# Relational attention by (tile, node block) visits: one-hot queries, graph-only one-hots made in the GCN stage, block sums kept in PSUM

## The chip, the core and the metric

The kernel runs on one core of one Trainium2 chip. The metric is the device time of one execution in microseconds; the times below are those of three runs. The program uses all five engines of the core: PE (matmuls), DVE and ACT (vector and scalar passes), POOL (here mostly the issuer of gathers) and SP (DMA queue), with semaphores set by hand.

## What is computed

Four graph layers run one after the other on N = 6250 nodes of 128 features and E = 100000 edges sorted by `dst`, each followed by a residual and a layer norm: two rounds of GAT, a GCN, a relational attention, and a gated layer. The change concerns the third:

```python
delta_t = (timestamps[dst] - edge_time) / (jnp.abs(time_coeff) + 1e-09)
time_mask = jax.nn.sigmoid(delta_t)[:, None]
rel_emb = rel_table[edge_type] * time_mask
src_emb = x[src]
weight_input = jnp.concatenate([src_emb, rel_emb, time_mask], axis=-1)
h = jax.nn.relu(weight_input @ W1 + b1)
dynamic_weights = jax.nn.sigmoid(h @ W2 + b2)
message = src_emb * rel_emb * dynamic_weights
q = (x[dst] @ Wq + bq).reshape(-1, NUM_HEADS, HEAD_DIM)
k = (message @ Wk + bk).reshape(-1, NUM_HEADS, HEAD_DIM)
v = (message @ Wv + bv).reshape(-1, NUM_HEADS, HEAD_DIM)
scores = (q * k).sum(-1) / HEAD_DIM ** 0.5
# softmax of scores over the edges of each dst, then
out = jax.ops.segment_sum(v * attn[..., None], dst, num_segments=N)
```

`timestamps` is `node_vec` (one number per node), `edge_time` is `edge_weight`, and `dst` is drawn as 6250 u^2, so the low nodes have many edges.

## The kernel before

Edges are cut into 784 tiles of 128 (an edge on each partition), four tiles make a group (196 groups, GE = 512 edges), and nodes are cut into 49 blocks of 128. A *visit* is a pair (group, block) in which the group has edges; there are 244. Tables of the visits (`blk_row`, `grp_row`, `slot_row`) are made in the first phase and lie in SBUF; an engine reads an entry into a register (`value_load`, which the trace shows as TENSOR_LOAD, FUSED_REGOPS and SEQ_ASSERT).

The GCN edge stage is `sum_edges`. POOL gathers the source rows of a group with four indirect DMAs (L558), 14 slots ahead; SP announces landed groups (L586); for each visit DVE makes the weighted one-hot of the destinations (L1404), PE multiplies it with the rows (four matmuls, L1439, after loading group and slot into registers, L613 and L616, and waiting at L1436 and L1437), and DVE adds the result to the block in `acc` (L1415).

The relational layer has these stages. `table_nodes("reln", ...)` writes per node `rel_tab` (x and x W1a + b1) and `q_tab` (query, query times key bias, node time). `rel_scores` goes over the groups, four slots ahead: POOL gathers `q_tab` rows by dst and `rel_tab` rows by src (L1715, L1717), eight indirect DMAs a group, and DVE makes the one-hot of the edge type (L1767), PE multiplies it with the relation table (L1848, L1849); DVE makes the time mask, the gate's logits and the messages (L1798), PE transposes these (L1856), ACT copies them (L1910), PE makes keys and values (L1864, L1868), DVE the scores, and ACT stores the values to `edge_v`. `segment_softmax` turns the scores to rows of 128 lanes (16 chunks of 8 heads, 6272 long), scans a maximum forward and backward (L948) over cuts where dst changes (L953, L954), subtracts and takes the exponential. `edge_sums("rel_e", ...)` goes over the 244 visits: DVE makes a one-hot of the destinations (L1068) and the weighted values (L1074), PE multiplies the four tiles into one PSUM bank (L1141), ACT copies it (L1113), POOL adds it to `acc` and `zrel` (L1033, L1034). Here group numbers are loaded by SP and ACT and block numbers by POOL, none by PE.

The order on each engine is the order of the code; loops are unrolled four times (RING).

## Time and profile before

| | us |
|---|---|
| three runs | 7642.58, 7649.85, 7660.61 |
| median | 7649.85 |
| span of the profiled execution (first to last instruction) | 7624.5 |
| busy in the span: POOL / DVE / PE / ACT | 4850.5 / 4255.8 / 4204.7 / 1225.5 |

The profiled execution is given by its span alone; the median of the runs is 25.4 us above it. The stretches of the first group of rows below are the GCN edge stage (2606 to 3596 us of the span), the score stage (3738 to 5738), the relational softmax (to 5901) and the relational sums (to 6273). How to read the rows below: in a table of stretches the columns are the stretch, its length, the busy time and count of records of PE, PE's weight load, DVE, ACT and POOL, the granted clock of PE as a share of 2.4 GHz, the DMA share and GB/s. A row of waits has who waited, for whom, us in total, times and the longest. A timeline row has start, duration, engine, line, instruction and in brackets the idle time before it with what ended it. A row by line has the count, shortest/median/longest duration in ns and the first and last start. A matmul of f32 shows as two records, one of bf16 as one. "PEldq" is PE's sequencer.

### The profile page before, as it was taken

The page shows a single profiled execution, that of the slowest core. Times are in us where ns is not written, and L with a number is a line of the kernel's source. Part 1 is how long each engine was busy: PE and PEld are TensorE (multiplying, and loading weights), DVE is VectorE, ACT ScalarE, POOL GpSimd, SP SyncE. Part 2 cuts the span into 40 slices and gives each one's busy share as a digit, 9 for nine tenths or more (in the row PEclk, how much of TensorE's full clock was granted, in tenths as well). Part 3 has the DMA queues.
Part 4 walks back from the last instruction along what each step waited for, and adds up shares of the span by engine and source line. Part 5 has one row for each costly group of instructions (what it writes and reads, how often), then busy time and mean ns, then how long its engine had stood idle before and what let it go on. Part 6 is the DMA issues. An engine that isn't in the chain of part 4 may idle for free. (4 is left out here: it accounts for less than half of the span.)

```text
span 7624.5 us, 128926 instructions
## 1 busy us (share of the span) xinstructions
PE 4204.7 (55%) x26049; PEld 3367.4 (44%) x26050; DVE 4255.8 (56%) x12325; ACT 1225.5 (16%) x2743; POOL 4850.5 (64%) x5209
## 2 busy tenths in 40 slices
PE   3651666661666244554466666666661773445555
PEld 2551655551655234444244444444441662334442
DVE  4992677992667523334655555555555994222335
ACT  1660001670000000000011111111110331000001
POOL 0775774675776277776277777777770761777760
PEclk7555777555688555555666666666665996555557
DMA  3873332783332122221354444444443651222210
GB/s 103 237 221 90 97 96 60 215 238 105 99 96 71 35 53 53 53 53 44 96 120 120 119 120 120 118 119 120 119 117 42 176 155 31 53 53 53 53 47 17
DMA packets 602429, 759.95 MB, mean 100 GB/s; under 512 B 278925, under 2 KB 354218, under 8 KB 601658
## 3 DMA queue, kind: packets, MB, share of 16 engines
q0 software_dynamic: 163360, 365.67, 18.7%
q1 hardware_dynamic: 354350, 239.63, 12.1%
q10 hardware_dynamic: 84672, 154.18, 6.3%
q14 instruction: 37, 0.30, 0.0%
q8 instruction: 10, 0.16, 0.0%
HBM read 625.93 MB, written 132.66 MB: 99 GB/s over the span
## 5 line engine op out<-in xcount | busy, mean ns | idle before, releaser
L558 POOL DMA_INDIRECT e_values<-gat_tab,src_slot x784 | 827.4, 1055 | 323.8 <-issue 237.7
L558 POOL DMA_INDIRECT gcn_e_rows<-gcn_tab,src_slot x784 | 742.0, 946 | 412.1 <-issue 235.2
L558 POOL DMA_INDIRECT ggn_e_rows<-ggn_tab,src_slot x784 | 740.5, 944 | 399.9 <-issue 234.4
L1141 PE MATMUL e_pso<-e_wv,e_oh 128*128 128x131 f32 x3904 | 770.2, 358 | 382.5 <-DVE e_wv L1074 284.9
L684 POOL DMA_INDIRECT g_stash<-gat_tab,src_slot x784 | 765.9, 977 | 242.6 <-issue 238.3
L1717 POOL DMA_INDIRECT s_rows<-rel_tab,src_slot x784 | 755.9, 964 | 239.0 <-issue 207.3
L1715 POOL DMA_INDIRECT s_qrows<-q_tab,s_dst_slot x784 | 739.8, 944 | 241.4 <-issue 238.5
L1141 PEld LDWEIGHTS e_pso<-e_wv,e_oh 128*128 128x128 f32 x3904 | 669.8, 256 | 483.2 <-ACT e_wv L1106 284.5
L1439 PE MATMUL ggn_e_pso<-ggn_e_rows,ggn_e_oh 128*128 x1952 | 491.4, 431 | 501.0 <-SPq L586 481.2
L1439 PE MATMUL gcn_e_pso<-gcn_e_rows,gcn_e_oh 128*128 x1952 | 484.6, 426 | 509.3 <-SPq L586 485.9
L1439 PEld LDWEIGHTS ggn_e_pso<-ggn_e_rows,ggn_e_oh 128*128 128x128 f32 x1952 | 423.3, 320 | 569.0 <-issue 569.0
L1439 PEld LDWEIGHTS gcn_e_pso<-gcn_e_rows,gcn_e_oh 128*128 128x128 f32 x1952 | 417.3, 316 | 576.5 <-issue 576.5
L834 PE MATMUL g_psc<-g_parts,g_oh 128*128 128x52 bf16 x9408 | 477.9, 222 | 301.6 <-ACT g_oh L710 147.1
L834 PEld LDWEIGHTS g_psc<-g_parts,g_oh 128*128 128x128 bf16 x9408 | 424.9, 121 | 354.7 <-issue 251.0
L1068 DVE TENSOR_TENSOR e_oh<-iota,dst_tab 128x512 f32<-128x512 f32 x488 | 338.4, 693 | 322.4 <-issue 277.2
L1769 DVE TENSOR_TENSOR s_dt<-s_qrows,w_g 128x4 f32<-128x4 f32 x196 | 32.0, 163 | 841.5 <-DMA s_rows<-rel_tab,src_slot 841.5
L1856 PE MATMUL s_pst<-ident,s_msg 128*128 128x128 f32 x784 | 210.8, 422 | 509.4 <-DVE s_msg L1798 509.4
L1864 PE MATMUL s_psk<-w_kv,s_msgT 128*128 128x128 f32 x1568 | 405.3, 440 | 145.7 <-ACT s_msgT L1910 145.7
L1415 DVE TENSOR_TENSOR acc<-acc,ggn_e_pso 128x128 f32 x244 | 70.2, 288 | 699.8 <-PE ggn_e_pso L1439 699.8
L1864 PEld LDWEIGHTS s_psk<-w_kv,s_msgT 128*128 128x128 f32 x1568 | 348.3, 327 | 222.0 <-issue 165.8
L1415 DVE TENSOR_TENSOR acc<-acc,gcn_e_pso 128x128 f32 x244 | 70.3, 288 | 647.6 <-PE gcn_e_pso L1439 647.2
L1856 PEld LDWEIGHTS s_pst<-ident,s_msg 128*128 128x128 f32 x784 | 134.0, 208 | 551.4 <-DVE s_msg L1798 551.4
(373 smaller groups left out, 8344.8 us busy)
## 6 DMA issues: line engine op xcount, KB each, us to landing
g_lo_rows<-lo_rows ACTq DMA_DIRECT2D x392, 256.0 KB
rel_e_values<-edge_v SPq DMA_DIRECT2D x244, 256.0 KB, 2.7
edge_v<-g_stash SPq DMA_DIRECT2D x196, 256.0 KB
e_values<-edge_v SPq DMA_DIRECT2D x196, 256.0 KB, 2.7
edge_v<-s_vs ACTq DMA_DIRECT2D x196, 256.0 KB
s_trow<-type_rows SPq DMA_DIRECT2D x196, 128.0 KB, 3.2
src_slot<-src_g SPq DMA_DIRECT2D x980, 2.0 KB, 1.7
g_stash<-gat_tab,src_slot POOLq DMA_INDIRECT x784
```

What stands on the lines that cost most here:

```text
L558: pool.indirect_dma_start(rows[:, k, t, :], None, tab[:, :], bass.IndirectOffsetOnAxis(ap=src_slot[:, k, t:t + 1], axis=0)).then_inc(s_row ...
L684: pool.indirect_dma_start(stash[:, k, t, :], None, gat_tab[l][:, :], bass.IndirectOffsetOnAxis(ap=src_slot[:, k, t:t + 1], axis=0)).then_i ...
L834: m = nc.tensor.matmul(ps_c[k % 2][:, a * GT + t, 0:NBP], oh[:, k, a * GE + t * P:a * GE + (t + 1) * P], part[:, a, n, :], start=(n == 0), ...
L1068: v_.tensor_tensor(oh[:, h, :, :], iota[:, :].unsqueeze(1).to_broadcast([P, GT, P]), dst_tab[:, bass.ds(v * GT, GT)].unsqueeze(2).to_broad ...
L1141: m = nc.tensor.matmul(ps_o[h][:, 0:D + cols], oh[:, h, t, :], wv[:, h, t, :], start=(t == 0), stop=(t == GT - 1))
L1415: v_.tensor_tensor(ab, ab, ps_o[k % 2][:, 0:D], ALU.add).then_inc(s_acc, 1)
L1439: m = nc.tensor.matmul(ps_o[k % 2][:, 0:D], oh[:, k % 2, t, :], rows[:, bass.ds(slot, 1), t, :].rearrange("p o d -> p (o d)"), start=(t == ...
L1715: pool.indirect_dma_start(qrows[:, k, t, :], None, q_tab[:, :], bass.IndirectOffsetOnAxis(ap=dst_slot[:, k, t:t + 1], axis=0)).then_inc(s_ ...
L1717: pool.indirect_dma_start(rows[:, k, t, :], None, rel_tab[:, :], bass.IndirectOffsetOnAxis(ap=src_slot[:, k, t:t + 1], axis=0)).then_inc(s ...
L1769: v.tensor_tensor(dt[:, s % 2, :], qrows[:, s, :, D + HEADS:QW].rearrange("p t o -> p (t o)"), w_g[:, bass.ds(g * GT, GT)], ALU.subtract). ...
L1856: n = nc.tensor.transpose(ps_t[:, T[t]], msg[:, t, :], ident[:, :])
L1864: n = mm(ps_k[:, t, :], msgT[:, T[t]], w_kv[:, 0, :], start=True, stop=True)
```

## The change

A new unit takes the place of the group in the relational layer: a *tile visit*, a pair (tile, block) in which the tile has edges. There are VT = 784 + 48 = 832, cut into 208 steps of four.

- `gcn_edges` replaces `sum_edges` for the GCN. In front of its edge loop it loads the edges as tiles on 112 partitions (ACT's queue) and makes by matmuls with one-hots (`table`, 56 f32 matmuls of 416 columns, and 56 of 257) what each tile visit needs: block (`blkv_row`), PSUM bank (`bank_row`), destination in the block (`drel_v`), source (`src_v`), edge weight, and rows for the one-hots and for the softmax's dst, which ACT stores to DRAM. Into each of the first 208 visits of the edge loop it puts a `static` part: ACT brings the digits of dst and type broadcast to all partitions, DVE makes two bf16 one-hots of 512 columns, ACT stores them to `oh_dram` (256 KB a step), and PE multiplies the dst one-hots with the node times of each tile's block, whose number it loads into a register. The sigmoid of the time difference is then taken once for all (`tm_v`).
- `rel_give` keeps the queries in SBUF as three bf16 parts (in `acc` and `tmp`) in place of `q_tab`.
- `rel_scores` goes over 208 steps: POOL gathers only `rel_tab` rows, SP brings the two one-hots, PE makes the queries as one-hot times the three parts of the block (12 bf16 matmuls and four register loads a step), adds the key bias by a matmul, ACT scales the relation rows by the time mask and copies the queries.
- `segment_softmax` works on 832 tiles, loads the second dst after the transposes, subtracts the maximum before turning back and takes the exponential part by part.
- `rel_sums` replaces `edge_sums` there: each tile visit is one matmul that adds into the PSUM bank of its block; bank and block are loaded into registers by PE for each; ACT takes a block's bank out when its last visit is done.

The diff, cut to its core:

```diff
+                        for t in range(TC):
+                            v.tensor_scalar(OH[:, t, :], viota[0:TP, :], ends[:, 0, t:t + 1], None, ALU.is_gt).then_inc(s_c, 1)
...
+                        for t in range(TC):
+                            v.scalar_tensor_tensor(OH[:, t, :], viota[0:TP, :], ends[:, 1, t:t + 1], OH[:, t, :], ALU.is_le, ALU.mult).then_inc(s_OH, 1)
...
+                        def front(n, k):
+                            for t in range(GT):
+                                col_ = bass.ds(n * GT + t, 1)
+                                i = v.tensor_scalar(oh[:, k % 2, t, :], iota[:, :], dst_tab[:, col_], w_tab[:, col_], ALU.is_equal, ALU.mult)
+                            i.then_inc(s_oh, 1)
+
+                        def back(n, k):
+                            b = dve.value_load(blk_row[0:1, bass.ds(n, 1)], min_val=0, max_val=BLOCKS - 1)
+                            dve.wait_ge(s_acc, n + 2)
+                            dve.wait_ge(s_o, n + 1 + RING)
+                            ab = acc[:, bass.ds(b * D, D)]
+                            v.tensor_tensor(ab, ab, ps_o[k % 2][:, 0:D], ALU.add).then_inc(s_acc, 1)
+
+                        def body(n, k):
+                            front(n + 1, k + 1)
+                            back(n, k)
+
+                        def static(i, k):
+                            n = i * RING + k
+                            dve.wait_ge(s_dig[k], i * 32 + 32)
+                            if not isinstance(i, int):
+                                dve.wait_ge(s_ost[k], i * 16)
+                                dve.wait_ge(s_nv, i * RING + (k + 1 - RING))
+                            v.tensor_scalar(oh2[:, k, 0:GE], dig[:, k, 0:GE], pid[:, 0:1], None, ALU.is_equal)
+                            v.tensor_scalar(oh2[:, k, GE:2 * GE], dig[:, k, GE:2 * GE], pid[:, 1:2], None, ALU.is_equal).then_inc(s_ohr, 1)
+
+                        front(0, 0)
+                        for k in range(RING):
+                            body(k, k)
+                            static(0, k)
...
+                        def table(n, left):
+                            for h in range(2):
+                                for t in range(TC):
+                                    m = mm(ps_v[n % 2][:, h, 0:HV], left(t), OH[:, t, h * HV:(h + 1) * HV], start=(t == 0), stop=(t == TC - 1))
+                            m.then_inc(s_tab, 1)
...
+                        table(0, lambda t: ids_t[:, t, 2 * P:2 * P + 1].to_broadcast([TP, P]))
+                        table(1, lambda t: ids_t[:, t, 0:P])
+                        for k in range(RC):
+                            if k >= 2:
+                                pe.wait_ge(s_rwc, k - 1)
+                            for t in range(TC):
+                                m = mm(ps_r[k % 2][0:VR, 0:2 * P + 1], OH[:, t, k * VR:(k + 1) * VR], ids_t[:, t, :], start=(t == 0), stop=(t == TC - 1))
+                            m.then_inc(s_rw, 1)
...
+                        def static(i, k):
+                            n = i * RING + k
+                            pe.wait_ge(s_ohr, n + 1)
+                            if not isinstance(i, int) or k >= 2:
+                                pe.wait_ge(s_nvc, i * RING + (k - 1))
+                            for t in range(GT):
+                                b = pe.value_load(blkv_row[0:1, bass.ds(n * GT + t, 1)], min_val=0, max_val=BLOCKS - 1)
+                                m = mm(ps_n[k % 2][:, t, :], oh2[:, k, t * P:(t + 1) * P], nvp[:, bass.ds(b, 1), :].rearrange("p o n -> p (o n)"),
+                                       start=True, stop=True)
+                            m.then_inc(s_nv, 1)
+
+                        for k in range(RING):
+                            body(k, k)
+                            static(0, k)
+                        with pe.Fori(1, ITERS // RING) as i:
+                            for k in range(RING):
+                                body(i * RING + k, k)
+                                static(i, k)
...
+                        def gather(r, k):
+                            pool.wait_ge(s_idx[k], r * 16 + 16)
+                            pool.sem_inc(s_turn, 1)
+                            for t in range(GT):
+                                pool.indirect_dma_start(rows[:, k, t, :], None, rel_tab[:, :],
+                                                        bass.IndirectOffsetOnAxis(ap=idx[:, k, t:t + 1], axis=0)).then_inc(s_row[k], 16)
...
+                        def queries(i, k, d):
+                            n, s, _ = at(i, k, d)
+                            if not isinstance(n, int) or n >= 1:
+                                pe.wait_ge(s_qe, n)
+                            for t in range(GT):
+                                b = pe.value_load(blkv_row[0:1, bass.ds(n * GT + t, 1)], min_val=0, max_val=BLOCKS - 1)
+                                for p_ in range(3):
+                                    m = mm(ps_q[:, t, :], oh[:, s, T[t]], q_parts[p_][:, bass.ds(b * D, D)], start=(p_ == 0), stop=(p_ == 2))
...
+                        def keys(i, k, d):
+                            n, _, _ = at(i, k, d)
+                            pe.wait_ge(s_mT, n + 1)
+                            if not isinstance(n, int) or n >= 1:
+                                pe.wait_ge(s_pq, n)
+                            mm(ps_k[:, :, :], ones3[:, :], bkp[:, :], start=True, stop=False)
                             for t in range(GT):
-                                n = mm(ps_k[:, t, :], msgT[:, T[t]], w_kv[:, 0, :], start=True, stop=True)
-                            n.then_inc(s_k, 1)
-                            pe.wait_ge(s_vs, g + 1)
+                                m = mm(ps_k[:, t, :], msgT[:, T[t]], w_kv[:, 0, :], start=False, stop=(t == GT - 1))
+                            m.then_inc(s_k, 1)
+                            if not isinstance(n, int) or n >= 1:
...
+                        def step(i, k):
+                            n = i * RING + k
+                            if not isinstance(i, int):
+                                dve.wait_ge(s_o, i * (RING * GT) + (k + 1 - RING) * GT)
+                            v.tensor_tensor(oh[:, k, :, :], iota[:, :].unsqueeze(1).to_broadcast([P, GT, P]),
+                                            drel_v[:, bass.ds(n * GT, GT)].unsqueeze(2).to_broadcast([P, GT, P]), ALU.is_equal)
+                            dve.wait_ge(s_val[k], i * 16 + 16)
+                            dve.wait_ge(s_we, n + 1)
+                            v.tensor_tensor(wv[:, k, :, 0:D].rearrange("p t (h d) -> p t h d", h=HEADS),
+                                            vr[:, k, :, :].rearrange("p t (h d) -> p t h d", h=HEADS),
...
+                        with pe.Fori(0, rounds) as i:
+                            for k in range(RING):
+                                n = i * RING + k
+                                pe.wait_ge(s_wv, n + 1)
+                                for t in range(GT):
+                                    b = pe.value_load(blkv_row[0:1, bass.ds(n * GT + t, 1)], min_val=0, max_val=BLOCKS - 1)
+                                    bank = pe.value_load(bank_row[0:1, bass.ds(n * GT + t, 1)], min_val=0, max_val=RING - 1)
+                                    pe.wait_ge(s_ev, b + 1)
+                                    nc.tensor.matmul(ps_b[:, bass.ds(bank, 1), 0:W].rearrange("p o d -> p (o d)"), oh[:, k, t, :], wv[:, k, t, :],
+                                                     start=False, stop=True, skip_group_check=True).then_inc(s_o, 1)
...
+                        for b in range(BLOCKS):
+                            n = act.value_load(ends_row[0:1, b:b + 1], min_val=1, max_val=VT)
+                            act.wait_ge(s_o, n)
+                            f(acc[:, b * D:(b + 1) * D], ps_b[:, b % RING, 0:D], ACT.Copy)
+                            f(zrel[:, b * HEADS:(b + 1) * HEADS], ps_b[:, b % RING, D:W], ACT.Copy).then_inc(s_tk, 1)
+                            act.wait_ge(s_tk, b + 1)
+                            f(ps_b[:, b % RING, 0:W], zero[:, :], ACT.Copy).then_inc(s_ev, 1)
```

What stands on PE in the GCN edge loop. A visit before (the next three matmuls follow in the same form):

```order
L613 TENSOR_LOAD grp_row
L613 ISA x2
L616 REGISTER_ALU
L616 TENSOR_LOAD slot_row
L616 ISA x2
L1435 REGISTER_ALU
L1436 REGISTER_ALU
L1439 ISA
L1439 MATMUL gcn_e_pso<-gcn_e_rows,gcn_e_oh 128x128
L1439 ISA
```

After it, the last matmul of a visit and the first of the four tiles of the static part (`vt_psr` is the PSUM tile of the node times):

```order
L1776 MATMUL gcn_pso<-gcn_rows,gcn_oh 128x128
L1786 ISA
L1786 TENSOR_LOAD blkv_row
L1786 ISA x2
L1787 ISA
L1787 MATMUL vt_psr<-vt_nv_pieces,tmp 128x3
L1786 ISA
L1786 TENSOR_LOAD blkv_row
```

Four register loads and four small matmuls have come between a visit's matmuls and the next visit's loads. On DVE in the same loop, the changed kernel has behind the add to `acc` (L1702) the two compares of the one-hots (L1714, L1715):

```order
L1698 TENSOR_LOAD blk_row
L1698 ISA x2
L1702 ISA
L1702 TENSOR_TENSOR acc<-acc,gcn_pso 128x128
L1714 TENSOR_SCALAR tmp<-tmp,vt_pid 128x512
L1715 TENSOR_SCALAR tmp<-tmp,vt_pid 128x512
L1694 TENSOR_SCALAR gcn_oh<-iota,dst_tab,w_tab 128x128 x4
```

Before, the add was followed by the next visit's one-hot at once. On PE in the relational sums, a step of four tiles before:

```order
L1133 ISA
L1138 REGISTER_ALU
L1141 MATMUL rel_e_pso<-rel_e_wv,rel_e_oh 128x136 x4
L1137 REGISTER_ALU
L1138 REGISTER_ALU
L1141 MATMUL rel_e_pso<-rel_e_wv,rel_e_oh 128x136 x4
```

and one tile visit of the changed kernel, a quarter of a step:

```order
L2361 ISA
L2361 TENSOR_LOAD blkv_row
L2361 ISA x2
L2362 REGISTER_ALU
L2362 TENSOR_LOAD bank_row
L2362 ISA x2
L2363 REGISTER_ALU
L2364 ISA
L2364 MATMUL r_psb<-r_wv,r_oh 128x136
```

The four matmuls of a step have moved apart, with two register loads ahead of each.

## Rows read from the trace of the kernel before

**Rows 1.** Stretches: GCN edges, scores, softmax, relational sums
```profile
2606.00:3596.00 990.00, 484.62 (x1952) 417.32 (x1952) 327.93 (x1220) 0.00 (x0) 742.03 (x784) 0.54 0.21 52
...
3738.00:5738.00 2000.00, 1327.08 (x5488) 949.18 (x5488) 1071.24 (x4707) 329.96 (x785) 1495.79 (x1569) 0.63 0.44 118
5738.00:5901.00 163.00, 22.31 (x110) 16.28 (x110) 95.35 (x42) 12.54 (x14) 0.00 (x0) 0.55 0.33 40
5901.00:6273.00 372.00, 285.80 (x1952) 244.43 (x1952) 363.88 (x490) 132.18 (x489) 274.88 (x488) 0.98 0.60 172
```

**Rows 2.** Waits in the GCN edge stage and the score stage
```profile
PE gcn_e_pso L1439 <- SPq L586: 485.9, 184, 14.8
...
DVE s_dt L1769 <- DMA s_rows<-rel_tab,src_slot: 841.5, 196, 9.5
```

**Rows 3.** Timeline of POOL, second gather of the GCN stage
```profile
2610.20 0.94 POOL L558 DMA_INDIRECT gcn_e_rows<-gcn_tab,src_slot  x1 [0.30 <-issue]
```

**Rows 4.** PE's sequencer in one visit of the GCN stage, by line
```profile
L613 PEldq TENSOR_LOAD <-grp_row x2: 301/302/303, 3541.5 to 3543.8; - x2
...
L616 PEldq TENSOR_LOAD <-slot_row x1: 306/306/306, 3542.3 to 3542.3; - x1
...
L1435 PEldq ALU_OP  x1: 32/32/32, 3542.9 to 3542.9; - x1
...
L1436 PEldq ALU_OP  x1: 32/32/32, 3543.0 to 3543.0; - x1
...
L1437 PEldq EVENT_SEMAPHORE  x1: 51/51/51, 3543.1 to 3543.1; - x1
...
L1439 PEldq FUSED_REGOPS  x4: 46/48/51, 3543.2 to 3543.6; - x4
```

**Rows 5.** Timeline of two GCN visits, the second pair back to back
```profile
2840.66 2.07 PE L1439 MATMUL gcn_e_pso<-gcn_e_rows,gcn_e_oh 128*128 x8 [3.01 <-SPq L586]
...
2842.89 0.29 DVE L1415 TENSOR_TENSOR acc<-acc,gcn_e_pso 128x128 f32 x1 [3.77 <-PE gcn_e_pso L1439]
...
3541.01 2.07 PE L1439 MATMUL gcn_e_pso<-gcn_e_rows,gcn_e_oh 128*128 x8 [2.89 <-SPq L586]
3543.32 1.72 PE L1439 MATMUL gcn_e_pso<-gcn_e_rows,gcn_e_oh 128*128 x8 [0.24 <-issue]
```

**Rows 6.** Timeline of the score stage, parts of one group
```profile
4706.73 0.60 ACT L1910 ACTIVATE s_msgT<-s_pst 128x512 f32<-128x512 f32 x1 [3.28 <-PE s_pst L1856]
...
4707.46 2.07 PE L1864 MATMUL s_psk<-w_kv,s_msgT 128*128 128x128 f32 x8 [0.76 <-ACT s_msgT L1910]
...
4709.32 1.92 PE L1868 MATMUL s_psv<-w_kv,s_msgT 128*128 128x128 f32 x8
...
4711.03 0.42 PE L1848 MATMUL s_psr<-rel_hm,s_oh 128*128 128x256 bf16 x1
...
4714.48 1.13 DVE L1798 SCALAR_TENSOR_TENSOR s_msg<-s_psr,s_gc,s_rows 128x128 f32<-128x128 f32 x4
...
4715.52 0.35 DVE L1767 TENSOR_SCALAR s_oh<-s_trow,s_tid 128x512 bf16<-128x512 bf16 x1
```

**Rows 7.** Score stage: a PE wait by line, then the timeline
```profile
L1846 PEldq EVENT_SEMAPHORE  x1: 51/51/51, 4717.7 to 4717.7; - x1
...
4719.40 1.92 PE L1868 MATMUL s_psv<-w_kv,s_msgT 128*128 128x128 f32 x8
```

**Rows 8.** Timeline of the relational softmax on DVE
```profile
5794.05 6.70 DVE L953 TENSOR_TENSOR acc<-rel_sm_dst,rel_sm_dst_before 128x6273 f32<-128x6273 int32 x1 [54.78 <-DMA rel_sm_dst_before<-dst_flat]
5800.78 3.43 DVE L954 TENSOR_SCALAR acc<-acc 128x6273 f32<-128x6273 f32 x1
5804.24 13.22 DVE L948 TENSOR_TENSOR_SCAN rel_sm_dst_before<-acc,tmp 128x6272 f32<-128x6272 f32 x1
```

**Rows 9.** Costliest DVE groups of the relational sums
```profile
L1074 DVE TENSOR_TENSOR rel_e_wv<-rel_e_values,rel_e_wv 128x512 f32<-128x512 f32 x244 | 228.1, 935 | 1.3 <-ACT rel_e_wv L1106 1.3
L1068 DVE TENSOR_TENSOR rel_e_oh<-iota,dst_tab 128x512 f32<-128x512 f32 x244 | 166.8, 684 | 0.0
```

More of the change, by code:

```diff
@@ L58 @@
 TYPES = 64
+TP = 112
+TC = TILES // TP
+VT = TILES + BLOCKS - 1
+ITERS = VT // GT
+HV = VT // 2
+VR = 104
+RC = VT // VR
+WIDTH = P * TC
 class Count:
@@ L470, in _ @@
                     v.memset(eps_c[:, :], EPS)
-                    dve.wait_ge(s_ld, NL + 32)
+                    v.memset(ones3[:, :], 1.0)
+                    link(v.tensor_scalar(hi_i[:, 0, :], dst_g[:, :], 7, None, ALU.arith_shift_right))
+                    link(v.tensor_scalar(hi_i[:, 1, :], src_g[:, :], 7, None, ALU.arith_shift_right))
+                    v.tensor_copy(hi_g[:, 0, :], hi_i[:, 0, :])
+                    v.tensor_copy(hi_g[:, 1, :], hi_i[:, 1, :])
+                    dve.wait_ge(s_ld, NL + 32)
+                    left = b_k
+                    for i in range(3):
+                        link(v.tensor_copy(bk_piece[:, i, :], left[:, :]))
+                        if i < 2:
+                            link(v.tensor_tensor(bk_rest[:, :], left[:, :], bk_piece[:, i, :], ALU.subtract))
+                            left = bk_rest
+                    dve.sem_inc(s_bk, 1)
                     for n, (s, d) in enumerate(trans):
@@ L1694, in rounds @@
                 def rounds(eng, body):
[L1696 to L1697 removed]
+                    with eng.Fori(0, LAST) as i:
                         for k in range(RING):
                             body(i, k, lambda d: True)
[L1700 to L1701 removed]
+                    for k in range(RING):
+                        body(LAST, k, lambda d: k + d < RING)
                 with nc.Block() as block:
@@ L1747, in _ @@
+                        rounds(sp, body)
                         for k in range(RING):
-                            body(0, k, lambda d: True)
-                        whole = (GROUPS - RING) // RING
-                        with sp.Fori(1, whole) as i:
-                            for k in range(RING):
-                                body(i, k, lambda d: True)
-                        for g in range(whole * RING, GROUPS):
-                            body(g // RING, g % RING, lambda d: g + d < GROUPS)
@@ L1755, in _ @@
-                        for k in range(RING):
-                            sp.wait_ge(s_out[k], GROUPS // RING * 16)
+                            sp.wait_ge(s_out[k], ITERS // RING * 16)
                     @block.vector
@@ L1832, in _ @@
-                        early(0, 1, 0)
-                        logits(0, 0, 0)
-                        messages(0, 0, 0)
+                            if has(2):
+                                messages(i, k, 2)
+                        for n in range(2):
+                            logits(0, n, 0)
+                            messages(0, n, 0)
                         rounds(dve, body)
-                        dve.wait_ge(s_sc, GROUPS + RING)
+                        dve.wait_ge(s_sc, ITERS)
@@ L1875, in body @@
                             if has(1):
                                 turn(i, k, 1)
-                        pe.sem_inc(s_r, 2)
-                        pe.sem_inc(s_mt, 1)
+                            if has(3):
+                                relations(i, k, 3)
+                            if has(1):
+                                queries(i, k, 1)
+                                keys(i, k, 1)
                         relations(0, 0, 0)
@@ L1882, in _ @@
                         turn(0, 0, 0)
+                        relations(0, 2, 0)
+                        queries(0, 0, 0)
+                        keys(0, 0, 0)
                         rounds(pe, body)
@@ L1887, in _, with scaled @@
                         f = nc.scalar.activation
-                        def time(i, k, d):
-                            g, s, _ = at(i, k, d)
-                            act.wait_ge(s_dt, g + 1)
-                            f(th[:, s % 2, :], dt[:, s % 2, :], ACT.Tanh, scale=half_rtc[:, :]).then_inc(s_th, 1)
+                        def scaled(i, k, d):
+                            n, s, _ = at(i, k, d)
+                            h = s % 2
+                            act.wait_ge(s_r, n + 1)
+                            if not isinstance(n, int) or n >= 2:
+                                act.wait_ge(s_z, n - 1)
+                            for t in range(GT):
+                                m = f(hm[:, h, t, :], ps_r[h][:, t, D:2 * D], ACT.Copy, scale=tm_v[:, bass.ds(n * GT + t, 1)])
+                            m.then_inc(s_hr, 1)
@@ L1919, in body @@
                                 turned(i, k, 1)
-                        act.sem_inc(s_vs, 1)
-                        time(0, 0, 0)
-                        time(0, 1, 0)
+                            if has(2):
+                                gate(i, k, 2)
+                            if has(3):
+                                scaled(i, k, 3)
+                            if has(1):
+                                query(i, k, 1)
+                        scaled(0, 0, 0)
                         gate(0, 0, 0)
+                        scaled(0, 1, 0)
@@ L1925, in _ @@
+                        gate(0, 1, 0)
                         turned(0, 0, 0)
-                        rounds(act, body)
+                        scaled(0, 2, 0)
+                        query(0, 0, 0)
+                        for k in range(RING):
+                            body(0, k, lambda d: True)
+                        with act.Fori(1, LAST) as i:
+                            for k in range(RING):
+                                body(i, k, lambda d: True)
+                        for k in range(RING):
+                            body(LAST, k, lambda d: k + d < RING)
```

717 lines of the change are left out of this document (491 added, 226 removed).

## The prediction

> **What bounds the kernel now.** I read the page first, then one table of stretches for the stages that the change touches, then the waits of each, then single visits on the clock. The page has POOL busiest (64%) with DVE and PE at 55%, which tells nothing by itself, since the stages have different limits. The table of stretches [rows 1] splits it. In the GCN edge stage (990 us) and in the relational score stage (2000 us) POOL is busy three quarters of the time, all of it with gathers; in the relational sums (372 us) DVE is at 98%. The waits say the same: in the GCN stage PE waits 485.9 us for SyncE, which only announces landed groups; in the score stage DVE waits 841.5 us for the rows of rel_tab [rows 2]. The pace is the issue of gathers: one starts every 1.25 us, 0.94 of it busy [rows 3]. So 784 gathers are 980 us and 1568 are 1960 us, and these are the two stages. The softmax between them (163 us) is a chain of long DVE scans.
>
> **What the edit does to the gathers.** 832 gathers of rel_tab rows replace 1568: by POOL the score stage would take 832 x 1.25 = 1040 us. POOL stops being its bound only if nothing else needs more than 5.0 us for each of the 208 steps of four tiles. So I cost each engine for one step.
>
> **A load into a register on PE.** The edit puts many of these on PE: four a step in the GCN stage, four a step in the scores, eight a step in the sums, 16 x 208 = 3328 in all. The GCN stage has the same instruction today, two a visit, and some visits come with nothing left to wait for. One such visit [rows 4]: the first load starts at 3541.5, the second at 3542.3, the instruction after it at 3542.9. Two loads with the address instruction between them take 1.4 us: about 0.65 for a load and 0.1 for the address, though the load's record is only 0.30. The register waits on L1436 and L1437 take 0.1 each; each of the four matmuls with its address instruction 0.13 (3543.2 to 3543.6). The whole visit takes 3543.8 - 3541.5 = 2.3 us, as the starts of its matmuls at 3541.01 and 3543.32 say [rows 5]. Nothing else was waited for: this is what the sequencer needs.
>
> The Trainium skill (Perfetto Trace Analysis, Sequencer Loop) says that an engine instruction is pushed into a queue, and a control instruction is executed by the sequencer itself. By that a load can't be queued with the matmuls, and the trace agrees: the visit before was still in the array while the loads ran, and the next one came no sooner for it.
>
> **GCN edge stage.** In a step PE does the visit of before (L1776) and then the new static part (L1786). PE's static part waits for the two one-hots that DVE makes only after adding the visit's sums, so the two engines hand to each other in turn:
> - matmuls of the visit 2.07 us, until DVE starts 0.16, its add 0.29 [rows 5]
> - two compares of 128x512 bf16 at 0.35 each, 0.70, and 0.13 back to PE (as from ACT to PE: 4706.73 + 0.60 to 4707.46): 0.83 [rows 6]
> - static part: two waits 0.2, four loads 4 x 0.65, four address-and-matmul 4 x 0.13, three address instructions 0.3: 3.6
> - next visit until its first matmul: 0.1 ahead of the load, then 3541.5 to 3543.32: 1.9 [rows 4, 5]
>
> Sum 8.85; I take 8.6, as some address instructions will pass while PE waits. 208 steps are 1789 us, and the 36 visits left 36 x 2.4 = 86. Ahead of them stand the new tables. Clearing and nine transfers 15 us, then DVE's one-hots: 7 passes of 832 columns at the rate of L954 (0.5 us each) and 7 at that of L953 (0.9) [rows 8], with the casts 15 us: 30 in all, an estimate. PE: 56 f32 matmuls of 416 columns and 56 of 257. Four matmuls of 128 columns take 1.71 us at the lower clock (4709.32 to 4711.03 [rows 6]), 0.43 each, so 1.39 and 0.86: 126 us at 1.2 GHz and 63 at 2.4. The relational sums are granted the full clock while PE works without long pauses [rows 1], so I take 70. With 5 us for the first digits, edge visits start at 105 us, where they start some 9 us in now, after four gathers and their landing. POOL fills its 14 slots in 14 x 5.0 = 70 us and stalls, but is far ahead afterwards. Stage: 105 + 1789 + 86 = 1980 us instead of 990: **+990**. Bounds: 7.6 a step (matmuls at 2.4 GHz, half of 2.07) to 9.0, tables 60 to 170 us: +770 to +1140.
>
> **Score stage.** POOL 5.0 us a step. DVE loses the time arithmetic and the digit compare and keeps at most 4.7: three passes of 128x512 at 0.68 [rows 9], two of four products at 1.13 [rows 6], 0.4 for small ones. ACT has three copies of 0.6 like L1910, four of a quarter of that size (0.3 each) and a small one: 3.3. PE's array: 12 f32 matmuls of 128 columns 5.1, 8 of 256 bf16 columns 1.7 (0.21 each), 12 query matmuls 1.3, the key bias of 512 columns 0.4: 8.5 us at 1.2 GHz, 4.3 at 2.4 (four f32 matmuls 1.71, as above). PE's sequencer: per query tile one address instruction 0.1, a load 0.65, three address-and-matmul 0.38: 1.13, four are 4.5; about ten waits and 21 plain matmuls 1.5. That makes 6.0, above POOL. Does the array's work hide behind the loads? The row on L1846 shows the sequencer at the wait after the keys at 4717.7, while the 16 records queued there run until 4721.3 [rows 7]. So at least 16 records can be queued. With no more, part of the keys would hold up the sequencer, some 1 us a step; I take 6.2, and 25 us to fill and drain: 208 x 6.2 + 25 = 1315 instead of 2000: **-685**. Bounds: 5.8 to 7.3, -770 to -455.
>
> The Trainium skill (TensorE: Matmul & The Clock Gate, Architectural detail: the array is 16x 32x32, not 1x 128x128) gives TensorE a queue of 64. By it a step's matmuls all fit and the step would be the sequencer's 6.0, 1273 us for the stage; by the 16 records alone it would be nearer 7.
>
> **Softmax.** 832 tiles for 784 stretch every long pass by 6%: four scans of 13.2, a pass of 3.4 and four of 6.7: +5 [rows 8]. A subtraction of 6656 columns comes (+7), the subtraction from PSUM and the single long exponential become one exponential per part (-5). The second load of dst begins later: +3. Together +10. The same rebuild in the two GAT softmaxes +2; the first phases lose a cast, a transfer and the hi_g work, -2; relational table stage without q_tab's store, -4.
>
> **Sums.** Before, a step of four tiles is one visit, 244 of them in 372 us, 1.5 each. After, each of 832 visits has two loads and a wait: by the visit above, 2.30 minus L1436 and L1437 (0.2) minus three address-and-matmul (0.39) = 1.7 us. A step also waits once and branches (0.2): 4 x 1.7 + 0.2 = 7.0, far above DVE's two passes, 0.68 + 0.94 [rows 9]. 208 x 7.0 = 1456, and 6 to start instead of 10 with the large memset gone: 1462 instead of 372: **+1090**. Bounds 1.6 to 1.85 a visit: +1000 to +1215. POOL's adds vanish, which is worth nothing, since PE is later.
>
> **Sum.** +990 - 685 + 10 + 1090 - 4 = +1401 on a span of 7624.5: 9026. The median of the runs is 25 above that span: **9050 us**.
>
> **Rivals.**
> - *The array stays at 1.2 GHz in the scores.* For it: the clock is 0.63 there today, and the queries leave thin stretches. Against: PE would then be busy without pause, as in the sums, where 0.98 is granted [rows 1]. A step would be 8.5 us, the stage 1790, the time 9530. Chance 0.11.
> - *No hand-over in the GCN step.* If DVE's compares were early, the step would be 2.3 + 3.6 = 5.9 and the stage 1420: 8490. For it: DVE is busy for a third of that stage [rows 1]. Against: the compares stand behind the add in DVE's program, and the add waits for PE. Chance 0.11.
> - *The register loads cost nothing.* If PE's sequencer ran ahead of its array far enough, the gathers would decide: GCN stage +35 (POOL's stall in the tables), scores 1065 (-935), sums 208 x 1.6 = 340 (-30), rest +6: 6725 us, faster. In round numbers 18 loads stand on the path of a step of each kind together (6 GCN, 4 scores, 8 sums), 208 x 18 = 3740; the +1400 is gone at 0.37 us less each, so where a load costs 0.3 us, the length of its record, the change comes out even. Against: the next instruction comes 0.65 after its start [rows 4]. Chance 0.06.
>
> **Numbers.** Forecast 0.72, its own range 8700 to 9450. The low clock reaches 9600, the missing hand-over 8490; the range 8550 to 9600 leaves out the faster rival and about half of the second. Under 0.2% a measurement of this kernel tells nothing. Faster 0.05, within 0.2% 0.01, slower 0.94.
>
> **What would show it.** GCN edge stage near 1980 us with POOL idle for half of it, PE's loads of blkv_row 0.85 to 0.9 us apart; scores 1315 us, PE's sequencer without waits; sums 1462 us with DVE below a quarter busy and matmuls 1.7 us apart. The forecast is wrong if loads of different registers overlap, if another engine's wait sets the score step (over 7 us), or if the tables of the GCN stage take much longer than 105 us.

## The result, and the profile after

| | us |
|---|---|
| changed kernel, four runs | 9267.29 to 9285.79, median 9271.05 |
| kernel before, four runs beside it | 7629.14 to 7660.61, median 7646.22 |
| ratio | 1.212, 95% interval 1.210 to 1.215 |
| span of the profiled execution after | 9284.0 |

The changed kernel is 21% slower. The forecast was 9050 in 8550 to 9600, slower with 0.94. The stretches of the changed kernel that answer to [rows 1] (GCN edge stage, scores, softmax, sums; columns as there):

```profile
2619.60:4668.70 2049.10, 702.76 (x3010) 543.61 (x3010) 473.54 (x1696) 45.50 (x236) 751.25 (x788) 0.53 0.34 80
4809.70:6243.00 1433.30, 1282.45 (x8528) 905.65 (x8528) 892.18 (x3328) 626.61 (x1665) 791.74 (x832) 0.90 0.53 153
6243.00:6421.00 178.00, 23.89 (x116) 18.64 (x116) 99.31 (x31) 15.20 (x26) 0.00 (x0) 0.55 0.33 38
6421.00:7914.00 1493.00, 679.32 (x1664) 417.15 (x1664) 288.30 (x420) 32.25 (x152) 154.55 (x208) 0.50 0.13 37
```

Against before these are +1059, -567, +15 and +1121 us; what is left (the span grew by 1659.5) is 31 us. The median of the runs lies 13 us below the profiled span here. In the GCN stage and the sums no engine is busy for half the time. That is how a bound by PE's sequencer, under which the trace lists the register loads, looks in a table of stretches: nothing is busy, since the sequencer's own instructions don't count. The waits say who is late, for the GCN stage (2733 to 4591), the scores and the sums:

```profile
DVE acc L1702 <- PE gcn_pso L1776: 1471.9, 208, 11.3
POOL gcn_rows L588 <- PE gcn_pso L1776: 1080.8, 171, 40.5
PE vt_psr L1787 <- DVE tmp L1715: 367.8, 191, 4.4
...
PE s_psq L2175 <- issue: 135.8, 255, 0.8
...
POOL r_wv L2321 <- PE r_psb L2364: 1307.9, 204, 10.6
DVE r_oh L2337 <- PE r_psb L2364: 1148.9, 204, 6.2
PE r_psb L2364 <- issue: 758.3, 783, 1.5
```

Where PE waited for SyncE's gathers [rows 2], POOL, DVE and ACT now wait for PE, and PE waits for "issue", for nothing that another engine does. The one wait of PE for DVE is the hand-over of the GCN step, 367.8 / 191 = 1.9 us each time. One GCN step on the clock:

```profile
3600.49 2.07 PE L1776 MATMUL gcn_pso<-gcn_rows,gcn_oh 128*128 x8 [1.74 <-issue]
...
3602.72 0.29 DVE L1702 TENSOR_TENSOR acc<-acc,gcn_pso 128x128 f32 x1 [7.05 <-PE gcn_pso L1776]
3602.93 0.35 DVE L1714 TENSOR_SCALAR tmp<-tmp,vt_pid 128x512 bf16<-128x512 bf16 x1
3603.19 0.35 DVE L1715 TENSOR_SCALAR tmp<-tmp,vt_pid 128x512 bf16<-128x512 bf16 x1
...
3604.43 0.18 PE L1787 MATMUL vt_psr<-vt_nv_pieces,tmp 128*128 x1 [1.87 <-DVE tmp L1715]
...
3605.61 0.19 PE L1787 MATMUL vt_psr<-vt_nv_pieces,tmp 128*128 x1 [0.99 <-issue]
...
3606.47 0.18 PE L1787 MATMUL vt_psr<-vt_nv_pieces,tmp 128*128 x1 [0.68 <-issue]
...
3607.38 0.18 PE L1787 MATMUL vt_psr<-vt_nv_pieces,tmp 128*128 x1 [0.72 <-issue]
...
3609.28 2.07 PE L1776 MATMUL gcn_pso<-gcn_rows,gcn_oh 128*128 x8 [1.72 <-issue]
```

From left to right through the engines: visit, add, two compares, four small matmuls with a load ahead of each, next visit: 8.79 us. The small matmuls are 1.18, 0.86 and 0.91 apart; the load ahead of the second is late, which the section on why comes back to. And PE in the sums, three tile visits 1.74 us apart, with the loads of two of them (PE's sequencer by line) below:

```profile
7000.25 0.81 PE L2364 MATMUL r_psb<-r_wv,r_oh 128*128 128x136 f32 x2 [0.91 <-issue]
...
7001.99 0.81 PE L2364 MATMUL r_psb<-r_wv,r_oh 128*128 128x136 f32 x2 [0.93 <-issue]
...
7003.73 0.81 PE L2364 MATMUL r_psb<-r_wv,r_oh 128*128 128x136 f32 x2 [0.93 <-issue]
```

```profile
L2361 PEldq TENSOR_LOAD <-blkv_row x2: 297/298/298, 7000.4 to 7002.1; - x2
...
L2362 PEldq TENSOR_LOAD <-bank_row x2: 296/296/297, 7001.2 to 7002.9; - x2
...
L2362 PEldq FUSED_REGOPS  x2: 151/151/151, 7001.5 to 7003.2; - x2
...
L2363 PEldq ALU_OP  x2: 32/32/32, 7001.8 to 7003.5; - x2
```

### The profile page after: what moved, and what is told of

The parts are those of the page before. It is cut to its first block and busy times, and to the rows that moved or that the text cites. A ratio compares the mean times of both kernels' runs of the same rounds, so it can differ in the third digit from the quotient of the medians.

```text
span 9284.0 us, 151606 instructions
## 1 busy us (share of the span) xinstructions
PE 4791.3 (52%) x29865; PEld 3631.0 (39%) x29866; DVE 4152.4 (45%) x11345; ACT 1471.7 (16%) x3537; POOL 4037.6 (43%) x4196
## 5 line engine op out<-in xcount | busy, mean ns | idle before, releaser
L588 POOL DMA_INDIRECT gcn_rows<-gcn_tab,src_slot x784 | 750.2, 957 | 1281.4 <-PE gcn_pso L1776 1087.0
L2062 POOL DMA_INDIRECT s_rows<-rel_tab,s_idx x832 | 791.7, 952 | 776.3 <-issue 509.2
L2364 PE MATMUL r_psb<-r_wv,r_oh 128*128 128x136 f32 x1664 | 679.3, 512 | 812.9 <-issue 758.3
L2364 PEld LDWEIGHTS r_psb<-r_wv,r_oh 128*128 128x128 f32 x1664 | 417.1, 311 | 1074.9 <-issue 1074.9
L2321 POOL COPY r_wv<-score 128x32 f32 (+1 forms) x208 | 154.5, 744 | 1509.2 <-PE r_psb L2364 1307.9
L1702 DVE TENSOR_TENSOR acc<-acc,gcn_pso 128x128 f32 x244 | 70.2, 288 | 1497.6 <-PE gcn_pso L1776 1497.4
L1776 PE MATMUL gcn_pso<-gcn_rows,gcn_oh 128*128 x1952 | 483.7, 426 | 402.6 <-issue 356.5
L2337 DVE TENSOR_TENSOR r_oh<-iota,drel_v 128x512 f32<-128x512 f32 x208 | 144.0, 693 | 1148.9 <-PE r_psb L2364 1148.9
L1787 PE MATMUL vt_psr<-vt_nv_pieces,tmp 128*128 x832 | 153.4, 184 | 894.5 <-issue 526.7
L1776 PEld LDWEIGHTS gcn_pso<-gcn_rows,gcn_oh 128*128 128x128 f32 x1952 | 416.1, 315 | 427.0 <-issue 427.0
L1787 PEld LDWEIGHTS vt_psr<-vt_nv_pieces,tmp 128*128 128x128 bf16 x832 | 86.4, 104 | 1004.9 <-issue 1004.9
```

The source lines that it names most:

```text
L588: pool.indirect_dma_start(rows[:, k, t, :], None, tab[:, :], bass.IndirectOffsetOnAxis(ap=src_slot[:, k, t:t + 1], axis=0)).then_inc(s_row ...
L1776: m = mm(ps_o[k % 2][:, 0:D], oh[:, k % 2, t, :], rows[:, bass.ds(slot, 1), t, :].rearrange("p o d -> p (o d)"), start=(t == 0), stop=(t = ...
L1787: m = mm(ps_n[k % 2][:, t, :], oh2[:, k, t * P:(t + 1) * P], nvp[:, bass.ds(b, 1), :].rearrange("p o n -> p (o n)"), start=True, stop=True)
L2062: pool.indirect_dma_start(rows[:, k, t, :], None, rel_tab[:, :], bass.IndirectOffsetOnAxis(ap=idx[:, k, t:t + 1], axis=0)).then_inc(s_row[ ...
L2321: nc.gpsimd.tensor_copy(wv[:, k, :, D:W], score[:, :, bass.ds(n * GT, GT)].rearrange("p h t -> p t h")).then_inc(s_we, 1)
L2337: v.tensor_tensor(oh[:, k, :, :], iota[:, :].unsqueeze(1).to_broadcast([P, GT, P]), drel_v[:, bass.ds(n * GT, GT)].unsqueeze(2).to_broadca ...
```

## The experiments

Nine kernels, all derived from the changed one. Below, "step" is a group of four tile visits; in the GCN stage it is one visit of the edge loop and the static part for four tile visits. The first six below were executed once each, the three that join several edits (from "All of it" on) four times. Executions of one kernel lie up to 30 us apart, so the six are judged by the length of the edited stage in their profile, and the totals only roughly. The span of a profiled execution is 1.5 to 2 us below that execution's own time.

**One load less in the sums.** The bank is the block number modulo 4, so a register operation gives it.

```diff
-bank = pe.value_load(bank_row[0:1, bass.ds(n * GT + t, 1)], min_val=0, max_val=RING - 1)
+bank = pe.snap(b & (RING - 1), min_val=0, max_val=RING - 1)
```

> The changed kernel, but PE gets the bank of a tile visit from the block number by one register operation (block and 3) in place of a second register load. The changed kernel's sums take 1493 us, 1.79 a visit, and the second load's start stands 0.74 us behind the first's. My theory (PE's sequencer sets the visit): a visit loses 0.74 and gains one register operation of about 0.1, so 1.15 a visit, sums about 960 us, the whole about 8740 us. Rival (the matmul, its bank's hand-over from ACT or the weighted values set the visit, and loads are hidden behind them): sums stay within 50 us of 1493, the whole at 9220 to 9290.

Measured: 8724.85 us. Its sums:

```profile
6420.50:7366.50 946.00, 678.65 (x1664) 416.64 (x1664) 287.83 (x420) 32.03 (x152) 154.59 (x208) 0.50 0.20 58
```

The busy times are within a microsecond of those in the changed kernel, and the stage is 547 us shorter (960 us were expected): 0.66 us for each of 832 loads, net of the register operation. The rival falls.

**The same load without its range check.**

```diff
-bank = pe.value_load(bank_row[0:1, bass.ds(n * GT + t, 1)], min_val=0, max_val=RING - 1)
+bank = nc.values_load(bank_row[0:1, bass.ds(n * GT + t, 1)], engines=(mybir.EngineType.PE,), min_val=0, max_val=RING - 1,
+                      skip_runtime_bounds_check_because="...")
```

> The changed kernel, but in the sums the load of the bank goes without its range check (the FUSED_REGOPS of 0.15 us and the SEQ_ASSERT of 0.02 behind each TENSOR_LOAD). The load and its check can so be priced apart: with the bank load gone altogether the visit fell from 1.79 to 1.13. My theory (the sequencer's time is that of every instruction, and the check takes 0.29 of a load's 0.65): a visit of 1.50, sums 1250 us, the whole about 9045. Rival (the TENSOR_LOAD's latency is the price and the check runs in its shadow): within 30 us of 9284.

Measured: 8998.21 us, 47 less than expected; half of that is ahead of the edit, as this execution came to the stage 23.5 us earlier than that of the changed kernel. The stage itself is as expected:

```profile
6397.50:7638.50 1241.00, 678.85 (x1664) 416.76 (x1664) 287.97 (x420) 32.06 (x152) 154.89 (x208) 0.50 0.15 44
```

252 us for 832 checks are 0.30 each. A load is thus about 0.36 for the TENSOR_LOAD and 0.30 for FUSED_REGOPS and SEQ_ASSERT.

**DVE's compares ahead of its add in the GCN loop.**

```diff
-def body(n, k):
+def body(n, k, between=None):
     front(n + 1, k + 1)
+    if between:
+        between()
     back(n, k)
...
-        body(i * RING + k, k)
-        static(i, k)
+        body(i * RING + k, k, lambda: static(i, k))
```

`front` makes the next visit's one-hot and `back` adds this visit's sums, so the static part's compares now stand between the two.

> The changed kernel, but in the GCN edge loop DVE makes a step's two one-hots before it adds the visit's sum to acc, so that PE's static part finds them ready. My theory (the two engines hand to each other in turn, 8.93 us a step): PE runs through without waiting, a visit of 2.3 and a static part of 3.6 are 5.9 us, in round numbers 6.0, the GCN stage 1440 us instead of 2049, the whole about 8670 us. Rival (PE's sequencer alone needs close to the 8.9, its loads being slower here than in the visit read before): the step stays over 8.0 and the whole above 9090 us.

Measured: 8669.44 us. The GCN edge stage:

```profile
2615.50:4068.60 1453.10, 664.50 (x3010) 526.98 (x3010) 489.15 (x1696) 45.73 (x236) 749.42 (x788) 0.54 0.47 113
```

596 us less, 2.9 a step: the second rival of the prediction, brought about by an edit. The changed kernel had the hand-over. Without it, and less 114 us of tables and 77 of last visits, the stage is 6.1 us a step, where one visit of before and a static part gave 5.9.

**One load for four block numbers, in the GCN stage alone.** A function `four(n)` takes the place of four loads:

```diff
+def four(n):
+    return nc.values_load_multi_w_load_instructions(blkv_row[0:1, bass.ds(n * GT, GT)], engines=(mybir.EngineType.PE,),
+                                                    min_val=0, max_val=BLOCKS - 1)[1]
...
+bs = four(n)
 for t in range(GT):
-    b = pe.value_load(blkv_row[0:1, bass.ds(n * GT + t, 1)], min_val=0, max_val=BLOCKS - 1)
+    b = bs[t]
```

> The changed kernel with one load for the four blocks of the GCN static part alone; DVE's compares stay behind its add. My theory (the loads stand in a row with the hand-over between PE and DVE): three loads with their address instruction go, 3 x 0.36 = 1.1 us, and 8.93 a step become 7.8 (the range checks of all four stay); the stage falls from 2049 to about 1815 us, the whole to 9050. Rival (with the compares behind the add the hand-over alone sets the step, and the loads pass in its shadow): stage within 30 us of 2049.

Measured: 8937.08 us.

```profile
2623.80:4337.40 1713.60, 668.63 (x3010) 543.24 (x3010) 473.43 (x1696) 45.49 (x236) 750.62 (x788) 0.53 0.40 95
```

335 us, 1.6 a step, with the hand-over left in, and a stage 101 us shorter than expected. So loads and hand-over stand in a row on one path. The 1.6 is more than my 1.1: a load's address instruction and the start of the next instruction go with it (0.46 each, 1.4), and the late load of each step (0.27 us over the others) is gone too; the load of four itself takes 0.04 more.

**The same in the score stage alone.**

> The changed kernel, but in the score stage one load instruction brings the four block numbers of a step into four registers (the range check of each stays). The score stage takes 1433 us, 6.8 a step. My theory (PE's sequencer sets the step): three loads with their address instruction go, 3 x 0.46 = 1.4 us, so 5.4 a step, the stage about 1150 us, the whole about 9000 us. Rival (a wait for another engine sets the step, for the sequencer waits about 0.9 us after the keys): the step stays above 6.5, the whole above 9210 us. If the load of four values takes four times as long as that of one, nothing is gained either, and its record shows it.

Measured: 8941.62 us. **And the four loads without their checks:**

> The changed kernel with its four loads a step in the score stage, but without their range checks. My theory: 6.8 - 4 x 0.29 = 5.65 us a step, the stage about 1190 us, the whole about 9045. If the excess over the 6.2 that I predicted came from PE's array and not from the sequencer, the step would go to 5.16, which is where one load for four left it, or stay above 6.3.

Measured: 8970.68 us. The score stages of the two:

```profile
4815.80:5905.50 1089.70, 1077.03 (x8528) 784.01 (x8528) 857.51 (x3328) 620.20 (x1665) 817.80 (x832) 0.99 0.68 201
```

```profile
4799.70:5943.30 1143.60, 1122.76 (x8528) 803.34 (x8528) 876.27 (x3328) 609.17 (x1665) 833.12 (x832) 0.99 0.67 191
```

344 us less (1.65 a step, where 1.4 were expected) and 290 less (1.4 a step, where 1.16 were). Neither figure is a clean price. With one load a step is 5.1 us (1089.7 less 22 us to fill and drain, by 208), POOL's four gathers 1.25 apart: a kernel below that also drops the four checks leaves the stage at 1090.7, so the first gain already ends at POOL's pace, and PE's sequencer could have given more. Without the checks the loads stay, late ones too, but the sequencer no longer stands at semaphore waits: in the changed kernel these held it for about 0.4 us a step, here for next to nothing. The granted clock went from 0.90 to 0.99 in both. Which of clock and shorter waits came of the other isn't shown.

**All of it**, and one wait for the banks in a step of the sums:

```diff
 bs = four(n)
+pe.wait_ge(s_ev, bs[GT - 1] + 1)
 for t in range(GT):
-    b = pe.value_load(blkv_row[0:1, bass.ds(n * GT + t, 1)], min_val=0, max_val=BLOCKS - 1)
-    bank = pe.value_load(bank_row[0:1, bass.ds(n * GT + t, 1)], min_val=0, max_val=RING - 1)
-    pe.wait_ge(s_ev, b + 1)
+    bank = pe.snap(bs[t] & (RING - 1), min_val=0, max_val=RING - 1)
```

> The changed kernel with all of it: one load for the four blocks of a step in the GCN static part, in the scores and in the sums, the bank by a register operation, one wait for free banks per step in the sums, and DVE's compares ahead of its add in the GCN loop. My theory: GCN step 2.3 for the visit, 0.2 + 0.4 + 1.15 + 0.5 for the static part = 4.6, which is below the 5.0 of POOL's four gathers, so the stage is about 115 + 208 x 4.8 = 1110 us; scores 1150; sums 0.2 + 0.4 + 1.15 + 0.1 + 4 x 0.25 = 2.9 a step, 605 us. The whole: 9284 - 940 - 285 - 890 = 7170, about 6% below the kernel before. Rival (register loads are not what the stages wait for): above 9000 us. If only the hand-over matters and not the loads: about 8700 us.

Measured: 7191.63 us (7179.88 to 7207.91), ratio to the kernel before 0.943 (0.940 to 0.945). GCN stage, scores and sums:

```profile
2615.70:3820.70 1205.00, 666.04 (x3010) 541.57 (x3010) 481.62 (x1696) 45.51 (x236) 750.98 (x788) 0.55 0.56 136
3960.60:5050.00 1089.40, 1077.42 (x8528) 785.02 (x8528) 859.57 (x3328) 618.96 (x1665) 815.79 (x832) 0.99 0.68 201
5227.50:5825.10 597.60, 452.63 (x1664) 387.02 (x1664) 287.79 (x419) 31.93 (x152) 154.54 (x208) 0.50 0.32 91
```

The whole is within 22 us of what was worked out, which is partly luck: the scores are 60 us better, the GCN stage 95 worse. My sum for that stage had left out the 36 visits behind the static part (77 us); with them and 114 us of tables taken off, a step is 4.9 for 4.8.

**And without the checks** behind the loads of `four` and of the slot (PE's wait for the banks now masks the block number with 63, one register operation more):

> The kernel with one load for four blocks, bank by a register operation and the compares first, now also without the range checks behind PE's loads of blocks and of the slot (the group's load, on which PE waits, keeps it). My theory: the GCN step on PE falls by 5 x 0.29 to 3.4 us, below POOL's pace, so the stage is POOL's, about 1045 us instead of 1203; the scores are POOL's already and stay at 1085; a step of the sums falls from 2.83 to about 1.8, where PE's array at the low clock takes over, 375 to 400 us instead of 596. The whole: 7180 - 158 - 200 = 6820 us. If the scores were still the sequencer's, they would fall by 1.16 a step to 845, and the whole to 6580. If the checks cost nothing: 7180.

Measured: 6819.71 us (6810.42 to 6821.34), ratio 0.894 (0.891 to 0.896).

```profile
2622.60:3669.30 1046.70, 577.19 (x3010) 515.60 (x3010) 478.42 (x1696) 45.49 (x236) 754.42 (x788) 0.55 0.62 156
3810.40:4901.10 1090.70, 1072.72 (x8528) 781.07 (x8528) 859.83 (x3328) 619.09 (x1665) 818.15 (x832) 0.99 0.68 200
5078.70:5454.90 376.20, 250.12 (x1664) 209.83 (x1664) 287.66 (x420) 31.99 (x152) 154.34 (x208) 0.99 0.49 145
```

The scores no longer answer to a cheaper load (1089.4 and 1090.7): the sequencer has stopped being their bound. The GCN stage is near POOL's pace, 784 gathers 1.25 apart being 980 us. The sums are back near the 372 of the kernel before, and within the 375 to 400 expected, but not for the reason given: I had PE's array at the low clock set the step, and 0.99 was granted.

**Eight GCN visits ahead of the tables** (PE's part; DVE's program changes in the same way).

```diff
+for n in range(EARLY):
+    body(n, n % RING)
 pe.wait_ge(s_ids, 1)
 pe.wait_ge(s_OH, TC)
 table(0, lambda t: ids_t[:, t, 2 * P:2 * P + 1].to_broadcast([TP, P]))
...
 with pe.Fori(1, ITERS // RING) as i:
     for k in range(RING):
-        body(i * RING + k, k)
+        body(i * RING + (EARLY + k), k)
         static(i, k)
```

> The same, and eight visits of the GCN edge loop are done ahead of the tables on PE and DVE, while ACT brings the edges; the static part runs eight visits behind. My theory: POOL's stall in the tables (from its 14th filled slot at 70 us to 115 us) shrinks to 10 to 20 us, so the stage is 25 to 35 us shorter than without, the whole about 6790. Rival (the tables move back by the eight visits' time and POOL stalls as long): within 10 us of the kernel without it.

Measured: 6782.65 us (6768.98 to 6798.42), ratio 0.890 (0.887 to 0.892). The stage, and POOL's stall in it:

```profile
2611.40:3632.40 1021.00, 578.24 (x3010) 516.29 (x3010) 480.30 (x1696) 45.50 (x236) 754.88 (x788) 0.55 0.64 160
```

```profile
2744.82 0.95 POOL L589 DMA_INDIRECT gcn_rows<-gcn_tab,src_slot  x1 [16.72 <-PE gcn_pso L1769]
```

26 us less in the stage and a stall of 16.7, as expected; in the changed kernel it was 40.5. This version is 11% faster than the kernel before, and takes 0.73 of the changed one's time (6782.65 by 9271.05).

## Why the prediction was right, and where it was short

The mechanism is shown: the sums answer to a load taken away and to a check taken away by the amounts worked out beforehand, the GCN stage to joined loads and to the hand-over, and the kernel with the loads joined and the hand-over gone is faster than the kernel before. The forecast was on the low side, in every stage. The steps in turn:

- *A load costs 0.65 [rows 4].* Shown in the sums: a load with its address instruction (0.65 + 0.1) less a register operation (0.1) is 0.65, and 0.66 was saved. The third rival, free loads, is out.
- *GCN stage +990: it was +1059.* The rows gave 8.85 a step, and I took 8.6. Over the stage it was 8.93, which is 208 x 0.33 = +69. What the sum lacked is a late load: the second of the four took 0.57 us (median) in place of 0.30 in every one of the 208 steps, 0.27 a step or some 55 us. Without it the step is 8.66, so the 0.25 that I had taken off was about right. One step's four loads:

```profile
L1786 PEldq TENSOR_LOAD <-blkv_row x4: 296/304/569, 3603.7 to 3606.6; - x4
```

  The tables took 114 us ahead of the first edge matmul instead of 105: the matmuls 66.5 for 70, but loading and one-hots 47 for 30, as DVE waited until 32 us into the stage for the transfers (the row below). The last 36 visits took 77 for 86. The lower bound of this stage was added up wrongly: 60 + 208 x 7.6 + 86 is 1727, which is +737 and not +770.

```profile
2652.06 0.17 DVE L1648 COPY vt_before<-vt_raw 112x6 int32<-112x6 int32 x1 [25.93 <-DMA vt_before<-in_dst]
```

- *Score stage -685: it was -567.* A mis-sized term: 6.8 a step for 6.2. The shortest spacings of the sequencer's records add up to about 6.1, near the 6.0 of my sum. Late loads add 0.3 (185 of 832, the third or fourth of a step, took over 0.35 us and up to 0.86), and 0.4 is time at the semaphore waits for DVE and ACT (L2161, L2182 and L2191), beyond the shortest that the trace has there. These two figures are averages over the sequencer's records of the stage. So PE's sequencer was not without waits, as the prediction had it. The first rival, an array at 1.2 GHz throughout, didn't come: 0.90 of 2.4 GHz was granted. Nor were 16 records the end of the queue: PE's sequencer stands at L2161's wait at 5505.2, when only three of the eight key records had begun, so 17 matmul records (5 of keys, 8 of values, 4 of transposes) with their weight loads were queued:

```profile
L2161 PEldq EVENT_SEMAPHORE  x1: 51/51/51, 5505.2 to 5505.2; - x1
```

```profile
5504.89 1.16 PE L2194 MATMUL s_psk<-w_kv,s_msgT 128*128 128x128 f32 x8
...
5505.89 1.06 PE L2199 MATMUL s_psv<-w_kv,s_msgT 128*128 128x128 f32 x8
```

  The Trainium skill (TensorE: Matmul & The Clock Gate, Architectural detail) gives a queue of 64; no run here shows where the end is.
- *Softmax +10: it was +15.*
- *Sums +1090: it was +1121.* 1.79 a tile visit for 1.75. DVE is busy for 19% of the stage, as said.
- *The rest -4: it was +31.* Most of that isn't shown to be work of the change: ahead of the GCN stage the profiled execution stood at 2620 and that of before at 2606, but the experiments, which alter nothing there, stood at 2599 to 2626; behind the sums it took 1370 us, 1355 to 1366 in the experiments and 1351 before.
- *No hand-over, chance 0.11.* Shown to be worth 596 us, and absent from the changed kernel only by the order of DVE's program.

Together 69 + 118 + 5 + 31 + 35 = 258 us above the 9026 that I summed. No error of one stage made up for that of another. The miss on the median is 221, as the median lies 13 us below this span where I had put it 25 above.

So what the change was worth lay under the loads. Once PE's sequencer is out of the way, half the gathers are a gain of 910 us in the scores (2000 to 1090), and the tables and the static part cost 57 in the GCN stage (990 to 1047).

## What to carry to other kernels

A register load is work of the engine that makes it, though no busy time shows it: count the loads in a loop, price one from two records that follow each other, and compare count times price with the pace of the stage before putting a table lookup on an engine. If a stage has no busy engine and its waits end in "issue", look at the sequencer's rows. There, load several values at once, compute what can be computed from a value already there, leave out range checks where the table was clamped, and in a loop where two engines hand to each other put the work that needs nothing ahead of the wait.

## What the runs showed of the hardware that was not expected

- One TENSOR_LOAD of four registers took 0.33 us in the scores and the sums of the kernel "All of it", one of a single register 0.30; the four range checks behind it still took 0.29 each, 1.16 us in all.

```profile
L653 PEldq TENSOR_LOAD <-blkv_row x1: 332/332/332, 5501.1 to 5501.1; - x1
```

- A load into a register can be late by its surroundings. The first two rows are the GCN and the score stage of the changed kernel, the third the GCN stage with the compares ahead of the add, where none is late by more than 0.1 us. The fourth is the GCN stage of "All of it", with the same order on DVE and one load of four: there most are late.

```profile
L1786 PEldq TENSOR_LOAD <-blkv_row x830: 294/305/665, 2740.0 to 4590.2; - x166
...
L2173 PEldq TENSOR_LOAD <-blkv_row x832: 295/306/855, 4822.7 to 6237.0; - x167
```

```profile
L1786 PEldq TENSOR_LOAD <-blkv_row x828: 296/301/394, 2739.9 to 3989.3; - x166
```

```profile
L653 PEldq TENSOR_LOAD <-blkv_row x205: 333/547/790, 2743.8 to 3736.2; - x103
```

  In the changed kernel's GCN stage, 200 of the 208 late loads end within 0.18 us of the end of the same issue on ACT's queue (L1596, the row below; the late load of that step runs to 3605.16). Other issues of ACT overlap loads that aren't late, and no experiment moves this one alone, so the cause stays open.

```profile
3604.66 0.41 ACTq L1596 DMA_DIRECT2D tmp<-typev_rows  x1
```

- At the head of the changed kernel's GCN stage ACT took 4 to 5.5 us for each of three issues that write a single row or element, and 0.25 to 1.02 us for eight others, single rows among them. Why isn't known (rows of ACT's queue):

```profile
2625.96 4.25 ACTq L1569 DMA_DIRECT2D vt_raw<-in_edge_type  x1
2630.24 0.79 ACTq L1568 DMA_DIRECT2D vt_w<-in_edge_weight  x1
2631.05 5.43 ACTq L1569 DMA_DIRECT2D vt_w<-in_edge_weight  x1
```

- The sums of "All of it" were granted 0.50 of 2.4 GHz with PE busy 453 of 598 us in eight matmul records a step, and 0.99 with 250 of 376 once the checks were gone. In one step of either, PE paused for about as long between the groups of eight (the idle time in brackets); its groups came 2.8 and 1.7 us apart:

```profile
5500.19 2.17 PE L2370 MATMUL r_psb<-r_wv,r_oh 128*128 128x136 f32 x8 [0.54 <-issue]
```

```profile
5300.55 1.19 PE L2374 MATMUL r_psb<-r_wv,r_oh 128*128 128x136 f32 x8 [0.50 <-issue]
```

  The four checks of a step, 4 x 0.29 x 208 = 241 us, are already more than the 221 us between the two, so nothing here shows that the clock gave any of it.
